# Expert stage: gathered rows turned in 32x32 blocks on VectorE instead of on TensorE

**Profile.** One profiled execution on the slowest core, in us unless ns is written; L12 is line 12 of the kernel. 1 busy time (PEld: TensorE's weight loads), 2 busy tenths in 40 slices (PEclk: granted clock), 3 DMA queues, 4 the chain that ended last, 5 costly groups with the idle time before them and its releaser, 6 DMA issues.

```text
span 5573.7 us, 148198 instructions
## 1 busy us (share of the span) xinstructions
PE 5338.1 (96%) x39556; PEld 4864.5 (87%) x39557; DVE 2176.1 (39%) x5031; ACT 1947.1 (35%) x3966; POOL 3190.3 (57%) x2320
## 2 busy tenths in 40 slices
PE   7999999999949999999999999999999999999998
PEld 6888888888849999999999999999999999999998
DVE  5777777777752222222222222222222222222222
ACT  3333333333313333333333333333333333333333
POOL 4677776777755555545555555555555555555554
PEclk9999999999969999999999999999999999999999
DMA  2111011111114555555555555555555555555554
GB/s 83 36 36 33 28 36 36 36 36 36 32 62 103 116 115 109 107 124 108 117 113 111 114 116 109 105 121 111 106 122 110 107 122 109 108 107 123 109 110 104
DMA packets 258622, 505.27 MB, mean 91 GB/s; under 512 B 118434, under 2 KB 118691, under 8 KB 249700
## 3 DMA queue, kind: packets, MB, share of 16 engines
q0 software_dynamic: 138640, 287.15, 28.6%
q1 hardware_dynamic: 119764, 214.89, 11.8%
HBM read 320.40 MB, written 181.48 MB: 90 GB/s over the span
## 4 chain that ended last, share of the span: by engine, by line
PE 68%; DMA 1%; issue 0%; POOL 0%; POOLq 0%; ACT 0%; ACTq 0%; SPq 0%; DVE 0%
PE bank L1603 21%; PE bank L1605 20%; PE bank L1604 20%; PE bank L1597 4%; PE bank L1624 3%; DMA out<-y,slot_b 1%; DMA slot_b<-slots 0%; DMA raw<-in_w_experts 0%; POOL wlo L1401 0%; DMA xg<-h_rows,slot_b 0%; POOL out L1494 0%; POOLq L1501 0%; ACT whi L1529 0%; DVE wlo L1401 0%; ACTq L1536 0%
## 5 line engine op out<-in xcount | busy, mean ns | idle before, releaser
L1603 PE MATMUL bank<-whi,xhi 128*128 x4352 | 1514.4, 348 | 16.3 <-issue 9.5
L1604 PE MATMUL bank<-wlo,xhi 128*128 x4352 | 1467.6, 337 | 0.0
L1605 PE MATMUL bank<-whi,xlo 128*128 x4352 | 1467.4, 337 | 0.0
L1494 POOL DMA_INDIRECT out<-y,slot_b x544 | 859.6, 1580 | 923.1 <-DMA out<-y,slot_b 675.3
L1487 POOL DMA_INDIRECT xg<-h_rows,slot_b x549 | 545.2, 993 | 883.8 <-DMA slot_b<-slots 294.8
L1416 DVE TENSOR_TENSOR hm<-sg,bank 128x384 f32<-128x384 f32 x544 | 301.5, 554 | 1617.4 <-ACT sg L1555 1617.4
L1603 PEld LDWEIGHTS bank<-whi,xhi 128*128 128x128 f32 x4352 | 817.5, 188 | 40.7 <-issue 39.8
L1604 PEld LDWEIGHTS bank<-wlo,xhi 128*128 128x128 f32 x4352 | 818.5, 188 | 0.0
L1605 PEld LDWEIGHTS bank<-whi,xlo 128*128 128x128 f32 x4352 | 816.6, 188 | 0.0
L1421 DVE TENSOR_TENSOR hlo<-bank,hhi 128x384 fp32r<-128x384 f32 x544 | 303.4, 558 | 1306.2 <-ACT hhi L1560 1306.2
L1566 ACT ACTIVATE y<-bank,slot_b 128x512 f32<-128x512 f32 x544 | 374.4, 688 | 1109.6 <-PE bank L1605 977.8
(11 more groups left out here) (213 smaller groups left out, 7543.1 us busy)
## 6 DMA issues: line engine op xcount, KB each, us to landing
raw<-in_w_experts SPq DMA_DIRECT2D x66, 2304.0 KB, 10.1
x<-in_x SPq DMA_DIRECT2D x66, 256.0 KB, 2.7
out<-x SPq DMA_DIRECT2D x64, 256.0 KB, 4.1
h_rows<-h SPq DMA_DIRECT2D x64, 256.0 KB, 2.0
slot_b<-slots SPq DMA_DIRECT2D x549, 1.0 KB, 1.7
xg<-h_rows,slot_b POOLq DMA_INDIRECT x549, 3.9
out<-y,slot_b POOLq DMA_INDIRECT x544, 4.8
slots<-pay,posi POOLq DMA_INDIRECT x512, 2.1
```

The costliest lines, as they stand in the source:

```text
L1494: pool.indirect_dma_start(out_d, bass.IndirectOffsetOnAxis(ap=slot_b[:, j, 0:1], axis=0), y[:, j % 4, :], None, compute_op=ALU.add).then_i ...
L1603: nc.tensor.matmul(out, hi, w_hi[:, bass.ds(at, width)], start=start, stop=False)
L1604: nc.tensor.matmul(out, hi, w_lo[:, bass.ds(at, width)], start=False, stop=False)
L1605: return nc.tensor.matmul(out, lo, w_hi[:, bass.ds(at, width)], start=False, stop=stop)
```

**Starting point.**

- time, median of 3 runs: 5569.84 us (5568.28 to 5572.82)
- profiled execution, its own time: 5575.74 us
- its span: 5573.7 us, granted TensorE clock 0.981
- PE busy: 5338.1 us (96%)
- DVE busy: 2176.1 us (39%)
- ACT busy: 1947.1 us (35%)
- POOL busy: 3190.3 us (57%)
- PE share of the chain that ended last: 68%

**Task.**

```
x = hidden_states.reshape(-1, D)                      # 8192 x 512
scores = softmax(x @ gate_w.T);  topk_w, topk_ids = top_k(scores, 8)
sorted_tokens = x[sort_idx // TOP_K]                  # rows by expert
g = ragged_dot(sorted_tokens, swapaxes(w_gate, 1, 2), group_sizes)   # F = 384
u = ragged_dot(sorted_tokens, swapaxes(w_up, 1, 2), group_sizes)
out = ragged_dot(silu(g) * u, swapaxes(w_down, 1, 2), group_sizes)
y = (unsorted(out) * topk_w).sum(over the 8)
```

**Patch.** The gathered rows `xg` (128 rows x 512) are turned by VectorE's 32x32 block transpose straight from SBUF into a new buffer `xT`. A call works on 32 partitions and four blocks; 16 calls turn a tile. Block row c of partition group c goes to partition group q for the q-th 128 columns, so that partition 32q+i of `xT` holds columns 128q+32k+i for the k-th product, in place of 128k+p for partition p. The gate and up weights are laid out on the host in the same order of rows; the down weights stay. ScalarE and VectorE split `xT` from SBUF where they read a PSUM bank before. VectorE turns tile t+2 during step t, eight calls before `low_h` and eight after it; `high_x` and `low_x` of tile t+1 now stand first in the step, ahead of `silu` and `hidden`. TensorE's transposes of the rows are gone.

```diff
+        xT = sb("xT", [P, 2, D])
...
+            def turn_x(t, j, quads=range(QUADS)):
+                j = j % GROUP
+                if 0 in quads:
+                    dve.wait_ge(gathered[j], turns(t, j, GROUP))
+                for q in quads:
+                    there = slice(32 * q, 32 * q + 32)
+                    for c in range(QUADS):
+                        here = slice(32 * c, 32 * c + 32)
+                        last = dve.transpose(xT[there, j % 2, :].rearrange("p (k n) -> p k n", k=DC)[:, :, here],
+                                             xg[here, j, q * P:(q + 1) * P].rearrange("p (k n) -> p k n", k=DC))
+                if QUADS - 1 in quads:
+                    last.then_inc(xT_d, 1)
+
             def low_x(t, j):
                 dve.wait_ge(xhi_d, t + 1)
                 need(dve, GU_p, t - 1)
-                dve.tensor_tensor(xlo[:, j % 2, :], xT_b[:, :], xhi[:, j % 2, :].bitcast(F32), ALU.subtract).then_inc(xlo_d, 1)
+                dve.tensor_tensor(xlo[:, j % 2, :], xT[:, j % 2, :], xhi[:, j % 2, :].bitcast(F32), ALU.subtract).then_inc(xlo_d, 1)
...
             def step(t, j):                      # VectorE
+                low_x(t + 1, j + 1)
                 hidden(t, j)
-                low_x(t + 1, j + 1)
+                turn_x(t + 2, j + 2, (0, 1))
                 low_h(t, j)
+                turn_x(t + 2, j + 2, (2, 3))
...
-                hold(pool, (map_there, 32), (slot_loaded[j], turns(t, j, GROUP)), (XT_p, t - GROUP + 1))
+                hold(pool, (map_there, 32), (slot_loaded[j], turns(t, j, GROUP)), (xT_d, t - GROUP + 1))
...
             def high_x(t, j):
-                act.wait_ge(XT_p, t + 1)
+                act.wait_ge(xT_d, t + 1)
                 need(act, GU_p, t - 1)
-                act.activation(xhi[:, j % 2, :], xT_b[:, :], ACT.Copy).then_inc(xhi_d, 1)
+                act.activation(xhi[:, j % 2, :], xT[:, j % 2, :], ACT.Copy).then_inc(xhi_d, 1)
...
             def step(t, j):                      # ScalarE
+                high_x(t + 1, j + 1)
                 silu(t, j)
-                high_x(t + 1, j + 1)
...
-            def transpose_x(t, j):
-                j = j % GROUP
-                pe.wait_ge(gathered[j], turns(t, j, GROUP))
-                need(pe, xlo_d, t)
-                for c in range(DC):
-                    last = nc.tensor.transpose(xT_b[:, c * P:(c + 1) * P], xg[:, j, c * P:(c + 1) * P], ident)
-                last.then_inc(XT_p, 1)
...
             def step(t, j):                      # TensorE
                 gate_up(t, j)
-                transpose_x(t + 1, j + 1)
                 if not is_first(t):
                     down(t - 1, j - 1)
                 transpose_hidden(t, j)
...
+    def expert_columns(w, quads=False):
         w = np.asarray(w)
         e, o, i = w.shape
+        w = w.transpose(0, 2, 1)
+        if quads:
+            w = w.reshape(e, P // 32, i // P, 32, o).transpose(0, 2, 1, 3, 4)
+        return w.reshape(e, i // P, P, o).transpose(0, 2, 1, 3).reshape(e, P, i // P * o)
```

More of the change, by code:

```diff
@@ L1323, in experts @@
     LATER = 7
+    QUADS = P // 32
     assert AHEAD + 1 < LATER < GROUP
@@ L1347, in experts @@
         gate_b, up_b = psum[0:4:2], psum[1:4:2]
-        xT_b, hT_b = psum[4], psum[5]
+        hT_b = psum[5]
         down_b = psum[6:8]
@@ L1356, in experts @@
         added = sems("added", GROUP)
-        (XT_p, xhi_d, xlo_d, GU_p, silu_d, hm_d, HT_p, hhi_d, hlo_d, D_p, y_d) = (
-            sem("moe_" + m) for m in "XT_p xhi_d xlo_d GU_p silu_d hm_d HT_p hhi_d hlo_d D_p y_d".split())
+        (xT_d, xhi_d, xlo_d, GU_p, silu_d, hm_d, HT_p, hhi_d, hlo_d, D_p, y_d) = (
+            sem("moe_" + m) for m in "xT_d xhi_d xlo_d GU_p silu_d hm_d HT_p hhi_d hlo_d D_p y_d".split())
         def field(t, f):
@@ L1425, in _ @@
             low_weights(dve, 0, GU, gu_hi, gu_split)
+            turn_x(0, 0)
             low_x(0, 0)
+            turn_x(1, 1)
             low_weights(dve, 0, DOWN, down_hi, down_split)
             def step(t, j):
+                low_x(t + 1, j + 1)
                 hidden(t, j)
-                low_x(t + 1, j + 1)
+                turn_x(t + 2, j + 2, (0, 1))
                 low_h(t, j)
+                turn_x(t + 2, j + 2, (2, 3))
             run(dve, step, last)
@@ L1637, in down @@
                 last.then_inc(D_p, 1)
-            transpose_x(0, 0)
             def step(t, j):
                 gate_up(t, j)
-                transpose_x(t + 1, j + 1)
                 if not is_first(t):
@@ L1660, in columns @@
         return np.ascontiguousarray(w.T.reshape(-1, P, w.shape[0]).transpose(1, 0, 2))
-    def expert_columns(w):
+    def expert_columns(w, quads=False):
         w = np.asarray(w)
         e, o, i = w.shape
-        return w.transpose(0, 2, 1).reshape(e, i // P, P, o).transpose(0, 2, 1, 3).reshape(e, P, i // P * o)
+        w = w.transpose(0, 2, 1)
+        if quads:
+            w = w.reshape(e, P // 32, i // P, 32, o).transpose(0, 2, 1, 3, 4)
+        return w.reshape(e, i // P, P, o).transpose(0, 2, 1, 3).reshape(e, P, i // P * o)
     arrays = {
@@ L1675 @@
         "w_route": columns(L0_ffn_gate_w),
-        "w_experts": np.concatenate([expert_columns(w) for w in (L0_ffn_w_gate, L0_ffn_w_up, L0_ffn_w_down)], axis=2),
+        "w_experts": np.concatenate([expert_columns(L0_ffn_w_gate, True), expert_columns(L0_ffn_w_up, True), expert_columns(L0_ffn_w_down)],
+                                    axis=2),
     }
```

**Effect.** New time over old: 1.1025, so slower.

The changed kernel takes 6142.49 us, median of four runs (6140.39 to 6146.82), against 5571.33 us before: a ratio of 1.1025, with a 95% interval of 1.1006 to 1.1044. It is 571 us slower, where 5390 us was forecast.

What follows compares the result with a forecast made beforehand. TensorE was taken to bound the expert stage before and after. Saving 190 us from 5571.33 us gave 5380 us; 10 us added for expert changes made 5390 us, range 5365 to 5620.

Steps and rivals of the forecast that it cites:

- 190 us gained on TensorE: Expert stage: four transposes a tile leave TensorE, 0.35 us a tile, 190 us over 544 tiles.
- 10 us lost at expert changes: Expert changes: weight splits on ScalarE and GpSimd crowd TensorE's slack of about 0.7 us, adding 10 us.
- VectorE's loop would be 6.1 us a tile: Expert stage, VectorE: turns 3.6 us, 5.4 us with the three old operations, plus some 0.75 us wait: 6.1 us.
- TensorE stays the bound: Expert stage: VectorE's 6.1 us loop stays below the 6.8 us left to TensorE, about 0.7 us to spare.
- a turn costs 0.23 us: VectorE, 16 turns a tile: about 0.09 us fixed plus time for elements, 0.23 us each, 3.6 us a tile.
- an alternative with the right size: VectorE: strided turns on 32 partitions cost 0.31 us, loop 7.4 us, time about 5710 us; chance of slower overall 0.21.
- keeps its 0.69 us: VectorE's low-part subtraction for the rows was priced at 0.69 us, as in the old trace.
- the wait for the high part: VectorE, new wait: the low part needs ScalarE's high part, which needs the last turn; some 0.75 us with latencies.

**Why the prediction was wrong.**

The forecast was 5390 us, 190 us gained on TensorE less 10 us lost at expert changes; the kernel took 6142 us, where the one before takes 5571 us. The step that failed is that VectorE's loop would be 6.1 us a tile, so that TensorE stays the bound. The main cause of the slower time is that VectorE, which got the work, became the bound, with a loop of 7.40 us where nothing disturbed it and 8.1 us on average, against 7.14 us a tile before. It did so in two ways, points 1 and 2, and each alone would have been enough to make the kernel slower: with cheap turns alone it took 5907 us, with the stalls taken away alone 5944 us, with both 5532 us.

1. **That a turn costs 0.23 us, so that VectorE's loop is 6.1 us: wrong.** A turn is one block transpose call of 32 partitions x 128 elements, 16 of them a tile. The estimate took a turn of 256 elements and the instruction behind it, which had started 0.36 us later, and scaled it. But both of those read and wrote all partitions. In the change every turn reads another partition group than the one before it, and 16 turns then start 0.31 us apart: 5.0 us a tile instead of 3.6. With nothing changed but the source group, so that successive turns mostly stay in one group (the rows are then not really transposed), eight of them took 1.76 us instead of 2.50, 0.22 us each, and the time fell from 6142 to 5907 us. The prediction had named an alternative with the right size, 0.31 us a turn and a loop of 7.4 us (measured: 7.40), but for the shape and the strides, which this run rules out; that the size fitted is luck. Its 5710 us left out the stalls of point 2. The Trainium skill, "VectorE: DVE Perf Modes", section "Two Vector instructions with no wait between them", states that an instruction is held until all earlier ones have finished when its input or output starts in another quadrant (32 partitions) than the last one's. By that rule 15 of the 16 turns are held, all but the one behind `hm`, the product of the gated and the up half; the traces agree, with starts 0.31 us apart for the held ones, 0.19 us apart for turns that stay in their group, and the turn behind `hm` starting 0.46 us after it, before its end (0.55 us).

2. **That `xlo`, the subtraction for the low part of the rows, keeps its 0.69 us: wrong, and the largest single term.** The price was that of a subtraction with one input in PSUM and one in SBUF. In the change both inputs lie in SBUF, and its mean went from 691 to 1310 ns: most took 693 ns, but 112 of 545 took longer, up to 6.7 us, and each of these met GpSimd's weight split, which reads SBUF too. That is 545 x 0.62 us = 337 us directly, and more behind it: TensorE waited 4.71 us after one of 5.84 us, and worked for about 4 us at half clock (granted 0.50) afterwards. With the turned rows in PSUM all `xlo` took 692 ns and the time was 5944 us, although a turn into PSUM made the loop 0.40 us a tile longer (218 us in all); by this estimate the stalls cost about 417 us of the 571. Where the turns were cheap, the same step to PSUM took the time from 5907 to 5532 us, 375 us. By the first figure 154 us are left of the 571, close to a loop of 7.40 us in place of 7.14 us a tile (141 us). The Trainium skill, "SBUF — State Buffer", section "Who interferes with whom", says that a VectorE instruction with two SBUF inputs contends with a GpSimd instruction that reads SBUF, as its second input comes through the shared read interface. The trace agrees: 5.84 us for one that started 1.4 us into a split of 6.72 us, a median of 0.69 us over all.

3. **That the wait for the high part adds 0.75 us to VectorE's loop: right in size (0.70 us), wrong in weight.** It was counted as harmless, since the loop would be shorter than TensorE's. On a bound engine it is paid in full. With silu and `hm` put first again, the loop was 6.94 us instead of 7.40 and the time 5946 us instead of 6142: in this kernel the new order was itself a loss of about 200 us.

4. **That TensorE's 0.35 us a tile are gained, 190 us: not in this stage, even with a light VectorE.** With turns that stay in their group and rows in PSUM, so with the prices that the prediction had assumed, the kernel took 5532 us and not 5390; with the old order of the step besides, 5564 us. With TensorE's register load for the next tile moved ahead of its wait instead, TensorE needed 6.67 us a tile (median; 7.10 before the change), and the kernel still took 5567 us. In these last two the chain that ended last runs through the additions to the output and the slot loads (DMA 39% and 40%, TensorE 11% and 8%); in the one of 5532 us it is still mostly TensorE's (57%, DMA 7%). Leaving out every second tile's addition took the kernel of 5564 us to 5462 us, but the kernel before the change only from 5570 to 5560. So GpSimd's line of gathers, additions and weight splits was a second limit, some 7.1 to 7.2 us a tile by an estimate from its timelines, right beside TensorE's 7.14. A busy share of 57% did not betray it: it spends its time waiting for its own transfers (675 us ahead of the additions alone, in the page of the kernel before). The step that failed here is again "TensorE stays the bound": it looked at the engine that got the work, and not at the one that was nearly the bound already. With that limit lifted the time was 5462 us, 108 us of the 190. Part of the rest is a gap of 0.2 us a tile ahead of gate and up, TensorE's register load and arithmetic behind its wait for `hm`: with the load moved ahead of the wait, gate and up started 0.25 us after the transposes of the hidden rows (median) instead of 0.50 us.

What stays open: what the kernel takes with both the register load moved ahead and additions left out, and what makes up the 32 us between the lightened kernel in the new order (5532 us) and the one in the old (5564 us), which ran on different chips. A kernel with real transposes, cheap turns and no stall was not tried.

**What to carry to other kernels.**

Before work is moved to an idle engine, price it by a row with the same operands in the same places: the same memory for each input, and the same change of partitions from one instruction to the next; a stall of an engine that is not the bound matters as soon as the bound engine waits behind it. Ask what is the second limit of the stage, not by busy shares but by the distance between the repeated operations of each queue over a full period, rare events included: it caps what any relief of the first can bring. When work is taken off an engine, look at what its sequencer does behind the next wait: a register load that caused no gap before can cause one now. Do not place an instruction that may be held up, or that waits for another engine's answer to the work just done, ahead of one that the bound engine is waiting for.

**What the runs showed of the hardware.**

- Turns of 32 partitions x 128 elements from SBUF to SBUF start 0.31 us apart when each changes the partition group that it reads (eight in 2.50 us), and 0.19 us apart within a group (eight with one change of group in 1.76 us).
- A turn into PSUM takes 323 ns, into SBUF 302 ns, and eight of them 2.63 to 2.72 us, not 2.50 to 2.53.
- A subtraction of 128x512 with two SBUF inputs took up to 6.7 us beside GpSimd's weight split (112 of 545 took more than 0.75 us, all of them beside a split), and 0.69 us without it; with one input in PSUM the longest of 545 was 0.694 us.
- After 4.7 us of idle time TensorE had the half clock: products of 384 columns started 0.32 us apart instead of 0.17, for about 4 us.
- A 1 KB slot load issued 1.4 us after a weight load of 2304 KB took 10.7 us to land (median 1.7 us); an addition on another queue, issued 1.2 us after the weight load, took 10.7 us too (median 4.8 us).
- TensorE's register load and the arithmetic behind it, standing behind a wait, kept the next products back by some 0.2 us a tile: 0.47 to 0.50 us from the transposes to the next products, 0.25 us with the load ahead of the wait.
